# Decoder layer with routed experts: another loop order around the expert tiles, sooner routing, row numbers read eight at a time, and a combine that adds in PSUM

## What was changed

- Loop order: on each engine the first slot tiles stand among the last steps of `cross` (`tiles_in_turn`). SyncE may start to load slot tiles one `cross` tile sooner, and issues the rows of slot tile t four steps ahead and its weights three steps ahead (before: both two ahead, weights first). ScalarE copies the transposed tile at another place of its step.
- Routing: a group's transposes, scores and places stand 1, 2 and 3 steps of `cross` sooner than before, and the indirect sends too. ScalarE instead of GpSimd copies the group's rows into the send buffer. The last group's steps are cut into smaller pieces that are spread over more slot tiles, its eight sends over slot tiles 16 to 34 instead of 12 to 19. The tables are built in other buffers.
- SyncE reads the row numbers of eight slot tiles at once (`numbers`), instead of one in each.
- The combine works by groups of four tiles instead of pairs of groups: TensorE adds X and the two rows in a PSUM bank by matmuls with the identity; VectorE takes the statistics from PSUM, and ScalarE normalises from PSUM. Before, GpSimd and VectorE made the two additions in SBUF.

```diff
-            return 1 if g >= G - 2 else 5
+            return 1 if g == G - 1 else 5
...
+        LATE_SENDS = {2: 2, 4: 4, 6: 5, 8: 6, 10: 7}
+        LAST_SENDS = {16: 0, 19: 1, 22: 2, 24: 3, 27: 4, 30: 5, 32: 6, 34: 7}
+
+        def T_at(g):
+            return GT * g + 6
+
+        def scores_at(g):
+            return GT * g + 7
+
+        def places_at(g):
+            return GT * g + 8
+
+        def due(i, at):
+
+            return next((g for g in range(G - 1) if at(g) == i), None)
+
+        def tiles_in_turn(cross, slot_tile, meanwhile):
+
+            for i in range(T):
+                cross(i, i % 2)
+            if not meanwhile:
+                slot_tile(-2, -2 % JB)
+                slot_tile(-1, -1 % JB)
+            cross(T, T % 2)
+            slot_tile(0, 0)
+            slot_tile(1, 1)
+            cross(T + 1, (T + 1) % 2)
+            slot_tile(2, 2)
+            cross(T + 2, (T + 2) % 2)
+            for i in range(3, J + 4):
+                slot_tile(i, i % JB)
...
-                    sp.wait_ge(hs["L1"], t - JB + 1)
-                sp.dma_start(w_now[:, q, :], wl1[:, bass.ds(known[t], 1), :].rearrange("d n h -> d (n h)"))\
-                  .then_inc(hs[f"w{q}"], 16)
-                row = nc.sync.value_load(row_tab[0:1, bass.ds(t, 1)], min_val=0, max_val=xbuf.shape[0] - P)
+                    numbers(mybir.EngineType.SP, row_tab, xbuf.shape[0] - P, t, first_row)
+                    expert_numbers(mybir.EngineType.SP, t, expert)
                 if later(t, JB):
                     sp.wait_ge(hs["T1"], t - JB + 1)
                 if later(t, XB):
                     put_wait(sp, t - XB)
-                sp.dma_start(xin[:, t % XB, :], xbuf[bass.ds(row, P), :]).then_inc(hs[f"x{q}"], 16)
+                sp.dma_start(xin[:, t % XB, :], xbuf[bass.ds(first_row[t], P), :]).then_inc(hs[f"x{q}"], 16)
+
+            def load_weights(t, q):
+                if later(t, JB):
+                    sp.wait_ge(hs["L1"], t - JB + 1)
+                sp.dma_start(w_now[:, q, :], wl1[:, bass.ds(expert[t], 1), :].rearrange("d n h -> d (n h)"))\
+                  .then_inc(hs[f"w{q}"], 16)
             def slot_tile(i, q):
-                of_tile(load_rows, i, q, -2)
+                of_tile(load_rows, i, q, -4)
+                of_tile(load_weights, i, q, -3)
             sent_all(sp, G_A)
             sp.wait_ge(f["tableA"], TABLE_A)
-            sp.wait_ge(b["s"], 2 * T)
-            slot_tiles(sp, slot_tile)
+            sp.wait_ge(b["s"], 2 * (T - 1))
+            for i in range(-4, J + 4):
+                slot_tile(i, i % JB)
...
-            for n in range(G // 2):
-                sp.dma_start(z_pair[n], z_v[:, 2 * n * GT:2 * (n + 1) * GT, :, :]).then_inc(o[f"z{n}"], 16)
+            for g in range(G):
+                sp.dma_start(z_group[g], z_v[:, g * GT:(g + 1) * GT, :, :]).then_inc(o[f"z{g}"], 16)
...
+                g = (i - GT * 2 - 1) // GT
+                sends = {1: (0, 1, 2), 2: (3, 4, 5), 3: (6, 7)}.get(i - GT * 2 - GT * g, ())
+                if not 0 <= g < G_A:
+                    sends = ()
+                if i == T + 1:
+                    sends = (0, 1)
+                if sends:
+                    send(g, sends[0])
                 stage_of(cross_tail, i, p, 3)
-                for n, part_of in ((12, (0, 1, 2)), (13, (3, 4, 5)), (14, (6, 7))):
-                    if (g := group_at(i, n)) is not None and g < G_A - 1:
-                        for c in part_of:
-                            send(g, c)
-                for n, part_of in ((12, (0, 1, 2, 3)), (13, (4, 5, 6, 7))):
-                    if group_at(i, n) == G_A - 1:
-                        for c in part_of:
-                            send(G_A - 1, c)
+                if sends:
+                    send(g, sends[1])
                 stage_of(b_weights, i, p, 1)
+                if len(sends) > 2:
+                    send(g, sends[2])
+                if i == T + 2:
+                    send(G - 2, 3)
...
-                if (g := group_at(i, 11)) is not None:
-                    route_copy(g)
-                if i == CROSS_END - 1:
-                    route_copy(G - 2)
...
-                pool.wait_ge(b["x2"], GT * (g + 1))
+                if (g := due(i, places_at)) is not None:
+                    route_ids(g)
+
+            def route_ids(g):
                 if g >= 1:
...
-                for k in range(K2):
-                    pool_copy(xg[:, k, :, 0:D], X[:, g * GT:(g + 1) * GT, :]).then_inc(f["xg"], 1)
+                               base=K2 * GT * g, channel_multiplier=K2 * T).then_inc(f["ids"], 1)
...
-                if i == 2:
-                    for c in range(3):
-                        send(G - 2, c)
-                if i == 3:
-                    for c in range(3, 6):
-                        send(G - 2, c)
-                if i == 4:
-                    for c in range(6, 8):
-                        send(G - 2, c)
-                if i == 11:
-                    route_copy(G - 1)
-                if 12 <= i < 12 + GT * K2:
-                    send(G - 1, i - 12)
-
-            slot_tiles(pool, slot_tile)
-
-            def add_first(g):
-                pool.wait_ge(o[f"z{g // 2}"], 16)
-                here_g = slice(g % 2 * GT, (g % 2 + 1) * GT)
-                nc.gpsimd.tensor_tensor(X[:, g * GT:(g + 1) * GT, :], X[:, g * GT:(g + 1) * GT, :],
-                                        z_pair[g // 2][:, here_g, 0, :], ALU.add).then_inc(o["ux"], 1)
-
-            def out_rstd(n):
...
-            add_first(0)
-            for n in range(G // 2):
-                add_first(2 * n + 1)
-                if n + 1 < G // 2:
-                    add_first(2 * n + 2)
-                out_rstd(n)
+                if i in LATE_SENDS:
+                    send(G - 2, LATE_SENDS[i])
+                if i == 13:
+                    route_ids(G - 1)
+                if i in LAST_SENDS:
+                    send(G - 1, LAST_SENDS[i])
+
+            tiles_in_turn(cross, slot_tile, False)
+
+            for g in range(G):
+                pool.wait_ge(o["var"], g + 1)
+                nc.gpsimd.tensor_tensor(frs[:, g, :], fve[:, g, :], mhalf[:, 0:GT], ALU.pow).then_inc(o["rstd"], 1)
         @block.scalar
...
                         b_q(i, c)
+                if p == 0 and not has(i):
+                    stage_of(b_pT, i, p, 2)
                 stage_of(lambda t, q: b_exp(t, q, 1), i, p, 1)
-                if p == 0:
+                if p == 0 and has(i):
                     stage_of(b_pT, i, p, 2)
                 if pair:
                     b_q(i, 3)
@@ -808,7 +819,7 @@
                     b_k(nc.scalar.copy, act, i, 2)
...
+                if (g := due(i, places_at)) is not None:
+                    route_rows(g)
+
+            def route_rows(g):
+                act.wait_ge(b["x2"], GT * (g + 1))
+                if g >= 1:
+                    act.wait_ge(f[f"sent{(g - 1) % 2}"], 16 * GT * K2 * ((g + 1) // 2))
+                for k in range(K2):
+                    nc.scalar.activation(xg[:, k, :, 0:D], X[:, g * GT:(g + 1) * GT, :], ACT.Copy).then_inc(f["xg"], 1)
             def route_T(g):
...
             def slot_tile(i, q):
+                of_tile(x_copy, i, q, -1)
                 of_tile(y_out, i, q, 3)
                 of_tile(silu, i, q, 0)
-                of_tile(x_copy, i, q, -2)
                 if i == 4:
                     route_T(G - 1)
-                if i == 7:
+                if i == 8:
                     route_exp(G - 1)
-            slot_tiles(act, slot_tile)
+                if i == 13:
+                    route_rows(G - 1)
+            tiles_in_turn(cross, slot_tile, False)
...
-                act.wait_ge(o["nb"], g // 2 + 1)
-                here_g = g % 2 * GT
-                for tt in range(here_g, here_g + GT):
-                    m = nc.scalar.activation(X[:, g * GT + tt - here_g, :], z_pair[g // 2][:, tt, 1, :], ACT.Identity,
-                                             bias=fnb[:, g // 2 % 2, tt:tt + 1], scale=frs[:, g // 2 % 2, tt:tt + 1])
+                act.wait_ge(o["nb"], g + 1)
+                for tt in range(GT):
+                    m = nc.scalar.activation(X[:, g * GT + tt, :], bank[SUM_BANK[g]][:, tt * D:(tt + 1) * D], ACT.Identity,
+                                             bias=fnb[:, g, tt:tt + 1], scale=frs[:, g, tt:tt + 1])
                 m.then_inc(o["yo"], 1)
...
-                if (g := group_at(i, 9)) is not None:
-                    route_scores(g)
-                if (g := group_at(i, 10)) is not None:
-                    route_pick(g)
-                if (g := group_at(i, 11)) is not None:
-                    route_where(g)
-                    route_gates(g)
+                if (g := due(i, scores_at)) is not None:
+                    score_add(g)
+                    score_shift(g)
+                    score_top(g)
+                    pick_which(g)
+                    pick_mask(g)
```

(198 more changed lines are left out.)

73 lines of the change are left out of this document (24 added, 49 removed).

## What the kernel has to compute

```python
# x: (64, 64, 128) = 4096 tokens of width 128; ctx_768: (64, 64, 96)
x = layernorm(x + self_attention(x))              # 16 heads of 64, causal, one key and value head
x = layernorm(x + cross_attention(x, ctx_768))    # 16 heads of 64
x = layernorm(x + ffn(x))

def ffn(x, Wr, br, Wl1, bl1, Wl2, bl2, biases_N): # 8 experts, 2 for each token
    scores = einsum('bsd,nd->bsn', x, Wr) + br
    w = softmax(scores)
    _, idx = top_k(scores + biases_N, 2)
    val = take_along_axis(w, idx); val = val / sum(val)
    h = einsum('md,ndh->nmh', x, Wl1) + bl1       # 128 -> 512, halves a and b
    y = einsum('nmh,nhd->nmd', silu(a) * b, Wl2) + bl2
    return einsum('mn,nmd->md', ew, y)            # ew: val at idx, 0 elsewhere
```

## The kernel as it stood

| | |
|---|---|
| median of 3 runs | 935.6 us (933.85 to 937.73) |
| the profiled execution | 938.14 us, span 936.2 us |
| busy share of the span | PE 89%, PEld 74%, DVE 75%, ACT 65%, POOL 51% |
| chain that ended last | PE 69%, DVE 11%, DMA 8%, issue 5%, SPq 4% |
| mean granted TensorE clock | 0.961 |

### Profiler output for the unedited kernel

How to read it: one execution, slowest core, us unless ns; L and a number is a source line. 1 busy time by engine, 2 the same in 40 slices (tenths; PEclk the granted TensorE clock), 3 DMA queues, 4 the chain that set the end, 5 groups by cost and what they waited for, 6 DMA issues and landing times.

```text
span 936.2 us, 22568 instructions
## 1 busy us (share of the span) xinstructions
PE 830.3 (89%) x7180; PEld 690.4 (74%) x7212; DVE 698.9 (75%) x2101; ACT 604.1 (65%) x1396; POOL 477.8 (51%) x461
## 2 busy tenths in 40 slices
PE   5799999999999988999999999999998588889910
PEld 4577777777777766888888888888886477778810
DVE  5878888888888766889898989898989465334345
ACT  2577767767767765777777777777775265555514
POOL 5366666665675742222244444444444367544553
PEclk9999999999999999999999999999998699999965
DMA  7499999000000000000000000000000266667542
GB/s 243 86 148 150 148 145 109 0 0 0 0 0 0 1 2 5 6 6 6 6 8 26 11 23 12 23 14 20 14 20 12 81 192 200 204 184 208 173 184 90
DMA packets 68806, 64.61 MB, mean 69 GB/s; under 512 B 5638, under 2 KB 54921, under 8 KB 68080
## 3 DMA queue, kind: packets, MB, share of 16 engines
q1 hardware_dynamic: 62016, 51.42, 28.4%
q0 software_dynamic: 4624, 9.61, 2.9%
q10 hardware_dynamic: 2080, 2.49, 0.8%
HBM read 35.37 MB, written 28.58 MB: 68 GB/s over the span
## 4 chain that ended last, share of the span: by engine, by line
PE 69%; DVE 11%; DMA 8%; issue 5%; SPq 4%; POOL 2%; ACT 2%; POOLq 0%; ACTq 0%; DVEq 0%
PE bank L1423 8%; PE bank L1475 7%; PE bank L1424 7%; PE bank L1425 7%; PE bank L1504 6%; PE bank L1510 6%; PE bank L1597 6%; DMA KBD<-xbuf 6%; PE bank L1621 4%; PE bank L1488 3%; PE bank L1722 3%; PE bank L1463 3%; PE bank L1609 3%; DVE KBD L356 2%; DVE L L1066 1%
## 5 line engine op out<-in xcount | busy, mean ns | idle before, releaser
L369 ACT COPY VBD<-bank 64x512 f32<-64x512 f32 x192 | 111.3, 580 | 23.5 <-PE bank L1425 20.7
L509 POOL TENSOR_TENSOR PR<-PR,rL 128x1024 f32<-128x1024 f32 x32 | 61.2, 1911 | 101.9 <-DVE rL L973 101.9
L504 POOL TENSOR_TENSOR rq<-ssq,mhalf 128x17 f32<-128x17 f32 x32 | 99.1, 3097 | 14.5 <-DVE ssq L935 14.4
L541 POOL TENSOR_TENSOR PR<-PR,rL 128x1024 f32<-128x1024 f32 x32 | 60.9, 1902 | 81.7 <-DVE rL L1069 81.5
L602 POOL DMA_INDIRECT zbuf<-PT,KBD x71 | 69.6, 980 | 52.1 <-ACT PT L868 43.7
L1350 DVE SCALAR_TENSOR_TENSOR stage<-bank,b_now,early 128x128 f32<-128x128 f32 x142 | 43.4, 346 | 67.0 <-ACT early L860 59.3
L546 POOL TENSOR_TENSOR rs<-ve,mhalf 128x1 f32<-128x1 f32 x32 | 17.8, 556 | 132.7 <-DVE ve L1082 132.7
L1722 PE MATMUL bank<-xT,w_now 128*128 128x128 f32 x568 | 77.2, 280 | 1.6 <-issue 1.6
L590 POOL DMA_INDIRECT xbuf<-xg,slot x64 | 63.6, 994 | 29.0 <-issue 16.8
L1597 PE MATMUL bank<-KBD,QT 128*64 128x128 f32 x1024 | 70.1, 279 | 5.7 <-DVE PR L1060 5.7
L1475 PE MATMUL bank<-KBD,QT 128*64 128x128 f32 x1024 | 70.1, 279 | 5.1 <-issue 0.7
(11 more groups left out here) (251 smaller groups left out, 2431.3 us busy)
## 6 DMA issues: line engine op xcount, KB each, us to landing
w_now<-in_wl SPq DMA_DIRECT2D x71, 256.0 KB, 3.3
xbuf<-blank SPq DMA_DIRECT2D x1, 17160.0 KB, 125.6
KBD<-xbuf SPq DMA_DIRECT2D x71, 65.0 KB
VBD<-zbuf SPq DMA_DIRECT2D x2, 1024.0 KB, 5.7
out<-X SPq DMA_DIRECT2D x8, 256.0 KB, 2.3
cT<-in_ctxT ACTq DMA_DIRECT2D x16, 96.0 KB, 2.0
zbuf<-PT,KBD POOLq DMA_INDIRECT x71, 3.0
wl_sb<-in_wl POOLq DMA_DIRECT2D x1, 1024.0 KB, 9.4
```

The source lines that it names most:

```text
L369: u = copy(VBD[h * SEQ:(h + 1) * SEQ, p, s, lo:lo + blocks, :], bank[CHUNK_BANK[c]][s * SEQ:(s + 1) * SEQ, :].rearrange("k (a d) -> k a d" ...
L504: nc.gpsimd.tensor_tensor(rq[:, :], ssq[:, :], mhalf[:, 0:HEADS + 1], ALU.pow).then_inc(a["pow"], 1)
```

## On the chip

Faster: a run takes 3.9% less time than it did.

The changed kernel takes 898.1 us, median of 4 runs (897.84 to 899.66), against 934.73 us for the kernel before: ratio 0.9607, 95% interval 0.958 to 0.9634, so 36.6 us less. Its profiled execution takes 898.2 us with a span of 896.4 us, 39.8 us less than the profiled execution of before.

The account below looks back on a forecast made before the run. TensorE was taken as nearly always busy up to about 720 us, with savings only behind that: gap 17 + slot tiles 16 + combine 12 = 45 us, so 890 us, 8 in 10 between 877 and 905 us.

Parts of the forecast that it names:

- three stretches: Behind about 720 us: the gap before the slot tiles, the slot tiles and the combine, forecast to give 17, 16 and 12 us.
- the term of the slot tiles: Slot tiles: 12% of some 148 us is waiting, 18 us, mostly for rows issued late; sooner rows give back 16 us.
- The gap between cross-attention and slot tiles: From 720 us to the first tile's first layer at 744.75 us: slot tiles start near 725 us, 19 us less, 17 kept.
- 17 of 19 us: Gap before the slot tiles: only 17 us of 19 kept, because TensorE's order now has it wait for the first rows.
- The switch to the second table: Slot tiles, sends ending at tile 34: named only in the slower case, where the slot tiles gain nothing at this switch.
- The combine: Last stretch: three further pairs of groups at 4 to 4.5 us instead of 6.9, and a shorter start, give 12 us.
- VectorE's 2 us a group: Combine: the additions leave GpSimd and VectorE; VectorE keeps 0.87 us of statistics and small work, about 2 us a group.
- The other side: Cross-attention: TensorE waits at seven sooner transposes, 8 us each, 56 us in all; time about 947 us; slower 0.03.

## Afterwards

### Why the prediction was right, and where its sum was too large

Forecast: 890 us within 877 to 905 us, faster with a chance of 0.95. Measured: 898.1 us against 934.73, a ratio of 0.9607 (0.958 to 0.9634). The direction held in all three stretches, and so did the main mechanism of each; the term of the slot tiles (16 us) was too large, and two smaller steps, named below, missed.

**The main cause.** TensorE limits the slot tiles wherever it is fed, and the change feeds it. From 700 us to the end of the slot tiles its idle time fell from 32.9 to 9.5 us, waits for the rows' DMA from 22.7 to 1.3 us; the combine, where TensorE had no work before, got 12.6 us shorter. Each part put back, and what it costs by the ratio to the kernel before and by the medians: SyncE's issue loop 14.4 or 17.2 us, the combine 12.1 or 12.4 us, the interleaving of the first tiles with the cross-attention 3.3 or 5.5 us, and on top of that the loads' sooner start 6.5 or 6.0 us. Together that is 36.3 or 41.1 us next to 36.6 us measured for all: the four parts account for the gain, but not to closer than some 5 us. The sooner start comes with the sooner routing: the last send of the first six groups went out at 712.7 us instead of 735.6, and SyncE's first load, which waits for it to land, at 716.7 instead of 738.9. Not undone alone were the sooner routing, the copy of the rows on ScalarE, and the distance and the order of SyncE's loads.

**The gap between cross-attention and slot tiles (forecast 17 us): right.** The prediction said that with sooner routing and the first tiles among the last cross steps the slot tiles start 17 us sooner. The first layer of the first tile starts 17.6 us sooner. Which half does it: with the tiles put behind all cross steps, and the loads still early, the kernel took 903.6 us, 5.5 us more; with the loads held back to 738.8 us as well, 909.55 us, with one wait of 6.2 us for rows. The two halves are about alike: the first tile starts at 743.0 us with both put back, at 735.6 us with the loads early and at 726.9 us with the interleaving as well; for the third tile that is 747.0, 740.6 and 735.4 us. The prediction kept 17 of 19 us because TensorE, in its order, would wait for the first rows. That step missed: between 700 and 730 us the trace shows no wait for rows, and TensorE does cross-attention work up to the first tile. That the allowance fitted was luck.

**The pace of the slot tiles (forecast 16 us): the cause was right, the term too large.** The prediction read 12% of waiting in a window of tiles, most of it for rows that SyncE issues late, and 1.75 us for a tile when nothing is loaded. Both hold: with SyncE's old loop put back alone the kernel took 915.3 us and TensorE waited 20 times for rows, and with the new loop the first layers start 1.76 us apart even while 217 GB/s are loaded (the window from 806 to 860 us: TensorE busy 53.69 of 54 us). But from the first layer of the first tile to that of the last the gain is 9.6 us, not 16. The base was nearly right: from 744.5 to 889.3 us TensorE was idle for 16.9 us where the prediction took 18, 13.7 us of it in waits for rows. Two things were left out of the term:

- The start is no longer a pure stretch of slot tiles. Between the first layers of tiles 1 and 2 there are 6.9 us, since the rest of the cross-attention stands there. Cross work that ended ahead of the first tile before now lies behind it: the third tile starts 12.7 us sooner (735.4 against 748.2 us), not 17.6. The 17 us of the gap and the 16 us of the tiles counted these some 5 us (6.9 less 1.76) twice.
- The switch to the second table. The last group's eight sends now end at tile 34, SyncE has to see them landed before it reads the numbers of tile 40, and two tiles take 4.79 and 3.27 us instead of 1.76 each, 4.5 us. With the sends at every second tile, ending at tile 30, the kernel took 894.9 us and the two tiles 1.76 us each. The prediction named this switch only among the ways to lose.

So the 136.1 us are 70 distances of 1.76 us (123.2 us), 5.1 us of cross-attention, 4.5 us at the switch, 0.9 us for the last tile's own first layer and 2.4 us of other work and waits, most of them where the last group is routed among the first tiles.

**The combine (forecast 12 us): right in size, its pace less so.** From the last tile's first layer to the end it is 12.6 us less, and with the old combine put back alone the kernel took 910.5 us. The prediction expected VectorE's 2 us a group to set the pace, 4 to 4.5 us for two groups. This step missed: it is TensorE, by a little, and two groups take 3.44 us: two additions of 0.86 us, 1.72 us a group, at full clock, against VectorE's 0.89 + 0.38 + 0.17 + 0.15 = 1.59 us and its gaps. ScalarE's normalisation of the first pair of groups starts 21.5 us behind the last first-layer matmul before and 16.0 us now (5.5 us less; forecast some 4), and from there to that of the last pair it is 10.3 instead of 18.2 us (7.9 us less; forecast 7 to 9), as the last pair before took only 4.4 us and not 6.9. The quicker pace and that shorter last pair offset each other. The Trainium skill's page "TensorE: Matmul & The Clock Gate" (section "Wait — 56ns, not 53.3ns?") gives 215.7 ns for 512 columns at 2.4 GHz; the addition of 512 columns in fp32 takes four times that here, 0.86 us, so the trace agrees if an fp32 product is four such passes, as the Trainium skill's page "FP8 and Floating Point Precision" (section "TensorE Precision Notes") lists for true fp32.

**The other side came in small.** The prediction feared that TensorE, in order, waits at each sooner transpose in the cross-attention, 56 us in all. From the first scores of the cross-attention to its last key products it took 342.8 us before (357.8 to 700.6 us) and takes 346.3 us in the changed kernel (357.2 to 703.5 us): 3.5 us more. This cost is already within the 17.6 us of the gap, which without it would have been some 21 us. TensorE is as busy as before (247.34 of 250 us from 400 to 650 us, 247.17 before), so it is not idle waiting at full length. Nor is it more work: the stretch holds the transposes and scores of six groups in both kernels (24 and 48 matmuls). A group of four tiles takes some 0.4 us longer (46.6 us from one group's transposes to the next, 46.2 before). Whether these are waits too short for the trace to show was not separated.

**The size in all.** The sum was 45 us, and the profiled executions differ by 39.8 us: the 5.2 us are the slot tiles' 6.4 us too much, less 0.6 us each that the gap and the combine gave more. The medians differ by 36.6 us, since the profiled execution of before (938.14 us) was one of its slower ones.

### What to carry to other kernels

When the busiest engine waits for a DMA in each step of a loop, look at the engine that issues: what it waits for, and what it does between that release and the issue; here it was two steps more of lead for the rows and one for the weights, the order of the two loads and a register read, together worth 14 to 17 us of 935 (the read alone 4 to 5 us). Count a stretch by the same two marks before and after; when work is interleaved, the start of one stretch moves ahead of the end of another, and two savings can hold the same us. And where a loop has a switch (here a second table that needs all sends), follow its last input to the first use: moving seven of eight sends ahead by up to four tiles gave 3 to 4 us more.

### What the runs showed of the hardware that was not expected

- A read of a row number on SyncE is short, but not what stands around it: from the issue of a tile's weights to that of its rows it took 1.10 us with the read (756.22 to 757.32 us, before) and 0.52 us from rows to weights without it (718.27 to 718.79 us, changed). Eight numbers in one load take 0.53 us, one alone 0.28 us. The Trainium skill's page "DMA: Bandwidth & Descriptors" (section "Latency and other measured facts") gives a floor of some 600 ns for such a load; here both are below it, and the measurement decides.
- GpSimd issues an indirect DMA in 0.98 us with 0.30 us behind it, nearly 1.3 us against 1.76 us for a slot tile. A put and a send in every second tile still fit, as the run with the sends sooner shows.
- The additions of X by matmul, eight groups ahead of the first data from `zbuf`, start right behind the last layer and last 7.13 us; TensorE then runs the combine at full clock (1.00 granted from 872 to 888 us), while before it did nothing there. Whether the clock would have stayed up without them was not tried.
